# A decoder block on one core: relative scores laid out by query in scratch, and transfers of 100 rows cut in 96 and 4

## What was changed

The scratch tensor of relative scores was laid out as head in group, row (group of heads and batch), query and key. Now a row holds query, head in group and key. So the four heads of one query and one group of heads are one run of 400 numbers in it, where they were four of 100. A batch's load was four transfers, one for each head in group, each with 400 runs of 400 bytes; it is one now with 400 runs of 1,600 bytes. The tile in the core's memory has the order query, group, head, key, and VectorE's additions read it in four runs of 100 at a stride. The copies out of PSUM in the second stage permute query and head. Apart from that, transfers of 100 rows (relative scores, v, x, the store of x2) are issued as one of 96 rows and one of 4, and the last 82 rows of a batch's context as 80 and 2; the semaphore counts follow. The same is done where batch 0 is loaded ahead.

```diff
+PIECES = (slice(0, 96), slice(96, 100))
...
+def move(sp, dst, src, done):
+
+    for part in PIECES:
+        sp.dma_start(dst[part], src[part]).then_inc(done, DMA)
...
-        rel_d = dram("rel_scratch", (HP, P, T * T))
+        rel_d = dram("rel_scratch", (P, T * HP * T))
...
-        rs = sb("rs", [P, NS, HP, QS * T])
+        rs = sb("rs", [P, NS, QS, HP, T])
...
-                    sp.dma_start(rel_d[:, :, n * QS * T:(n + 1) * QS * T].rearrange("h p f -> p h f"),
-                                 rs[:, n % NS, :, :]).then_inc(st[n % NS], DMA)
+                    sp.dma_start(rel_d[:, n * QS * HP * T:(n + 1) * QS * HP * T],
+                                 rs[:, n % NS].rearrange("p q h k -> p (q h k)")).then_inc(st[n % NS], DMA)
...
-                copy(rs[:, n % NS, hs, o:o + QB * T], pr[:, hs, 0:QB * T]).then_inc(ok, 1)
+                copy(rs[:, n % NS, o:o + QB, hs, :],
+                     pr[:, hs, 0:QB * T].rearrange("p h (q k) -> p q h k", q=QB)).then_inc(ok, 1)
...
                 def load_rel(b):
                     if after(b, 1):
                         sp.wait_ge(add_ok, HG * b)
-                    for n in range(HP):
-                        heads = row(rel_d[n].rearrange("(o b) f -> b o f", b=B), b)
-                        sp.dma_start(rel[:, n * HG:(n + 1) * HG, :],
-                                     heads.rearrange("o (q k) -> q o k", q=T)).then_inc(ld_rel, DMA)
+                    heads = row(rel_d.rearrange("(o b) f -> b o f", b=B), b)
+                    move(sp, rel.rearrange("q o h k -> q o (h k)"), heads.rearrange("o (q f) -> q o f", q=T), ld_rel)
...
-                    sp.dma_start(vt[:], row(v_d, b)).then_inc(ld_v, DMA)
+                    move(sp, vt, row(v_d, b), ld_v)
...
-                    sp.dma_start(xin[:], row(x, b)).then_inc(ld_x, DMA)
+                    move(sp, xin, row(x, b), ld_x)
...
-                    sp.dma_start(cn[par][0:CR, CF, :], c[CF * P:C]).then_inc(ld_cn[par], DMA)
+                    for part in (slice(0, 80), slice(80, CR)):
+                        sp.dma_start(cn[par][part, CF, :], c[CF * P:C][part]).then_inc(ld_cn[par], DMA)
...
-                    sp.dma_start(row(x2_d, b), x2[:]).then_inc(st_x2, DMA)
+                    move(sp, row(x2_d, b), x2, st_x2)
...
-                            nc.vector.tensor_tensor(sc[:, h, :].rearrange("q h k -> q (h k)"), p_s[n][0:T, 0:HP * T],
-                                                    rel[:, h, :].rearrange("q h k -> q (h k)"), ALU.add).then_inc(add_ok, 1)
+                            nc.vector.tensor_tensor(sc[:, h, :], p_s[n][0:T, 0:HG * T].rearrange("q (o k) -> q o k", o=HG),
+                                                    rel[:, :, n, :], ALU.add).then_inc(add_ok, 1)
```

More of the change, by code:

```diff
@@ L493, in __init__ @@
         self.wo_raw = pair[:, 0:HG * D].rearrange("p (n d) -> p n d", d=D)
-        self.rel, self.sc = (pair[0:T, n * NH * T:(n + 1) * NH * T].rearrange("q (h k) -> q h k", h=NH) for n in (0, 1))
+        self.rel = pair[0:T, 0:NH * T].rearrange("q (o h k) -> q o h k", o=HG, h=HP)
+        self.sc = pair[0:T, NH * T:2 * NH * T].rearrange("q (h k) -> q h k", h=NH)
         self.nmax, self.sums, self.rsum = sb("nmax", [T, NH]), sb("sums", [T, NH]), sb("rsum", [T, NH])
@@ L513, in load_rel @@
         sp.wait_ge(self.wolo_ok, 1)
-        for n in range(HP):
-            heads = rel_d[n].rearrange("(o b) f -> b o f", b=B)[0]
-            sp.dma_start(self.rel[:, n * HG:(n + 1) * HG, :],
-                         heads.rearrange("o (q k) -> q o k", q=T)).then_inc(self.ld_rel, DMA)
+        heads = rel_d.rearrange("(o b) f -> b o f", b=B)[0]
+        move(sp, self.rel.rearrange("q o h k -> q o (h k)"), heads.rearrange("o (q f) -> q o f", q=T), self.ld_rel)
     def scores(self, pe, qt, kt, bank):
@@ L528, in add @@
     def add(self, dve, bank):
-        dve.wait_ge(self.ld_rel, HG * DMA)
+        dve.wait_ge(self.ld_rel, 2 * DMA)
         for n in range(HG):
@@ L532, in add @@
             dve.wait_ge(self.qk_ok, n + 1)
-            self.nc.vector.tensor_tensor(self.sc[:, h, :].rearrange("q h k -> q (h k)"), bank[0:T, n, 0:HP * T],
-                                         self.rel[:, h, :].rearrange("q h k -> q (h k)"), ALU.add).then_inc(self.add_ok, 1)
+            self.nc.vector.tensor_tensor(self.sc[:, h, :], bank[0:T, n, 0:HG * T].rearrange("q (o k) -> q o k", o=HG),
+                                         self.rel[:, :, n, :], ALU.add).then_inc(self.add_ok, 1)
     def peak(self, dve):
@@ L1098, in _ @@
                         sp.dma_start(first["memt"].rearrange("p g t -> p (g t)"), mem_d[0]).then_inc(sem("p3_ld_mem"), DMA)
-                        sp.dma_start(first["xin"], x[0]).then_inc(sem("p3_ld_x"), DMA)
+                        move(sp, first["xin"], x[0], sem("p3_ld_x"))
                         sp.wait_ge(st_v[0], DMA)
-                        sp.dma_start(first["vt"], v_d[0]).then_inc(sem("p3_ld_v"), DMA)
+                        move(sp, first["vt"], v_d[0], sem("p3_ld_v"))
                     if t == 17:
@@ L1109, in read_out @@
                 hs = slice(half * HALF, (half + 1) * HALF)
-                n, o = e // (QS // QB), e % (QS // QB) * QB * T
+                n, o = e // (QS // QB), e % (QS // QB) * QB
                 eng.wait_ge(r_ok, e + 1)
@@ L1372, in step @@
                         if move is load_x and left(i, 4):
-                            sp.wait_ge(st_x2, DMA * GB)
+                            sp.wait_ge(st_x2, 2 * DMA * GB)
                             norm.load(sp, g0)
@@ L1400, in step @@
                     if there(b):
-                        pool.wait_ge(ld_x, DMA * (b + 1))
+                        pool.wait_ge(ld_x, 2 * DMA * (b + 1))
                         nc.gpsimd.tensor_tensor(xin[:], xin[:], bo_row[:], ALU.add).then_inc(xb_ok, 1)
@@ L1504, in step @@
                     if there(b):
-                        dve.wait_ge(ld_rel, HG * DMA * (b + 1))
+                        dve.wait_ge(ld_rel, 2 * DMA * (b + 1))
                         for n in range(HG):
@@ L1532, in step @@
                         if after(b, 1):
-                            dve.wait_ge(st_x2, DMA * b)
+                            dve.wait_ge(st_x2, 2 * DMA * b)
                         nc.vector.tensor_tensor(x2[:], p_x2[0:T, :], xres[:], ALU.add).then_inc(x2_ok, 1)
@@ L1621, in attention @@
                 def attention(b):
-                    pe.wait_ge(ld_v, DMA * (b + 1))
+                    pe.wait_ge(ld_v, 2 * DMA * (b + 1))
                     if after(b, 2):
@@ L1678, in down @@
                             pe.wait_ge(x2_ok, b)
-                        pe.wait_ge(ld_cn[par], turn(b, par) * 2)
+                        pe.wait_ge(ld_cn[par], turn(b, par) * 3)
                     for c in part:
@@ L1833, in _ @@
                     weights.load(sp, n)
-                sp.wait_ge(sem("p3_st_x2"), DMA * B)
+                sp.wait_ge(sem("p3_st_x2"), 2 * DMA * B)
                 sp.wait_ge(router.ct_ok, 1)
@@ L1889, in _ @@
                 gelu(g, 0, 0)
-                act.wait_ge(sem("p3_st_x2"), DMA * B)
+                act.wait_ge(sem("p3_st_x2"), 2 * DMA * B)
                 gelu(g, 0, 1)
```

## What the kernel has to compute

```python
def attention(x):                      # 16 heads of 32, M and z give a global part
    q, k, v = proj(Wq), proj(Wk), proj(Wv)
    rel_pos = rel_emb[clip(i - j, -512, 512) + 512]          # (100, 100, 32)
    scores = einsum('bhqd,bhkd->bhqk', q, k)
    scores = scores + einsum('bhqd,qkd->bhqk', q, rel_pos)   # the relative scores
    attn = softmax(scores / sqrt(32))
    local = einsum('bhqk,bhkd->bhqd', attn, v)
    return (gate * local + (1 - gate) * global_part) @ Wo.T + bo

x = x + attention(layernorm(x))
x = x + gelu(layernorm(x) @ ctx.T) @ ctx                     # ctx: (32, 722, 512), one per batch
x = x + experts(layernorm(x))                                # 8 experts, 2 by router, hidden 256
```

## Where the time went without the edit

| | before |
|---|---|
| median of the runs | 1605.47 us |
| profiled execution's own time | 1601.29 us |
| its span | 1599.5 us |
| TensorE (PE) busy | 1499.5 us (94%) |
| VectorE (DVE) busy | 811.1 us (51%) |
| ScalarE (ACT) busy | 766.9 us (48%) |
| GpSimd (POOL) busy | 224.4 us (14%) |
| DMA packets, and those under 512 bytes | 170328, 60482 |

### Its profile

How to read it: one execution, slowest core, us unless ns; L and a number is a source line. 1 busy time by engine, 2 the same in 40 slices (tenths; PEclk the granted TensorE clock), 3 DMA queues, 4 the chain that set the end, 5 groups by cost and what they waited for, 6 DMA issues and landing times. The chain is left out here.

```text
span 1599.5 us, 27130 instructions
## 1 busy us (share of the span) xinstructions
PE 1499.5 (94%) x9291; PEld 1111.2 (69%) x9291; DVE 811.1 (51%) x1507; ACT 766.9 (48%) x2048; POOL 224.4 (14%) x306
## 2 busy tenths in 40 slices
PE   4999999995998999999999989899999999999998
PEld 4888887874555555555555545788888788888887
DVE  5767655554444444444444445565455454544444
ACT  3646563333776666666666663442322322223232
POOL 1000000002332222222223323310000000000000
PEclk9999998997999999999999999999999999999999
DMA  5444527986787888877777886412020100201010
GB/s 151 159 150 141 186 103 257 365 287 192 240 253 247 261 261 257 259 254 247 247 247 247 257 286 191 141 49 73 1 80 1 61 20 1 80 0 67 0 41 14
DMA packets 170328, 254.79 MB, mean 159 GB/s; under 512 B 60482, under 2 KB 89282, under 8 KB 170254
## 3 DMA queue, kind: packets, MB, share of 16 engines
q1 hardware_dynamic: 170254, 253.80, 49.1%
HBM read 187.41 MB, written 66.36 MB: 159 GB/s over the span
## 5 line engine op out<-in xcount | busy, mean ns | idle before, releaser
L1862 ACT ACTIVATE p_h_hi<-p_ph,p_b_col 128x512 fp32r<-128x512 f32 (+2 forms) x112 | 72.1, 643 | 295.7 <-PE p_ph L61 295.6
L1435 ACT ACTIVATE p_rel_sc<-p_rel_sc,p_nmax 100x100 f32<-100x100 f32 x496 | 179.9, 365 | 40.5 <-DVE p_nmax L1516 40.5
L1925 DVE SCALAR_TENSOR_TENSOR arena<-p_po,p_gts,arena 128x512 f32<-128x512 f32 x180 | 134.9, 750 | 112.9 <-PE p_po L61 112.3
L1684 PE MATMUL p_px<-p_cn,p_gt 128*100 128x512 f32 (+1 forms) x384 | 182.3, 612 | 0.1
L59 PE MATMUL p_ph<-p_xnt_hi,p_w_lo 128*128 128x512 f32 (+2 forms) x448 | 168.6, 376 | 7.2 <-PEq L1319 4.2
L1660 PE MATMUL p_pup<-p_ct,p_xnt 128*100 128x360 f32 (+1 forms) x512 | 164.3, 473 | 9.2 <-ACT p_xnt L1463 7.2
L60 PE MATMUL p_ph<-p_xnt_lo,p_w_hi 128*128 128x512 f32 (+2 forms) x448 | 165.8, 370 | 0.0
L61 PE MATMUL p_ph<-p_xnt_hi,p_w_hi 128*128 128x512 f32 (+2 forms) x448 | 165.7, 370 | 0.0
L59 PE MATMUL p_po<-p_w_hi,p_h_lo 128*128 128x512 f32 x400 | 156.8, 392 | 2.1 <-DVE p_h_lo L1899 2.1
L60 PE MATMUL p_po<-p_w_lo,p_h_hi 128*128 128x512 f32 x400 | 155.8, 390 | 0.0
L61 PE MATMUL p_po<-p_w_hi,p_h_hi 128*128 128x512 f32 x400 | 155.8, 390 | 0.0
(11 more groups left out here) (237 smaller groups left out, 2927.6 us busy)
## 6 DMA issues: line engine op xcount, KB each, us to landing
p_ct<-in_ctx_t SPq DMA_DIRECT2D x32, 1444.0 KB, 7.7
p_cn<-in_ctx_n SPq DMA_DIRECT2D x32, 1280.0 KB
rel_scratch<-p_rs SPq DMA_DIRECT2D x10, 2000.0 KB, 8.4
p_rel_sc<-rel_scratch SPq DMA_DIRECT2D x128, 156.2 KB
p_w_raw<-in_w SPq DMA_DIRECT2D x32, 256.0 KB, 2.9
p_xt<-in_x SPq DMA_DIRECT2D x8, 800.0 KB
xn_scratch<-p_xn SPq DMA_DIRECT2D x8, 800.0 KB
q_scratch<-p_q SPq DMA_DIRECT2D x8, 800.0 KB, 3.6
```

The costliest lines, as they stand in the source:

```text
L1435: last = nc.scalar.activation(sc[:, h, :], sc[:, h, :], ACT.Exp, bias=nmax[:, h:h + 1], scale=SCALE, accum_out=sums[:, h:h + 1])
L1684: last = nc.tensor.matmul(p_x2[0:T, :], gt[0:r, c, :], cn[par][0:r, c, :], start=c == 0, stop=c == CC - 1)
L1862: nc.scalar.activation(h_hi[:, slot(e, j), 0:n], p_h[j][:, 0:n], ACT.Gelu, bias=bias)
L1925: nc.vector.scalar_tensor_tensor(out=dst, in0=p_o[u % 3][:], scalar=gts[g.par][:, t, e:e + 1], in1=acc[:, t, :], op0=ALU.mult, op1=ALU.add ...
```

## Expected

TensorE was taken to set mixing's pace at some 19 us a batch, with idle time to remove: 1605.5 less 36.3 (30.6 GpSimd's scalings, 5.7 v) gives 1569, with a little from the clock 1568 us; range 1555 to 1590.

## Measured

Faster: a run takes 3.7% less time than it did.

The kernel after took 1546.9 us (median of 4 runs, 1544.37 to 1548.08), the kernel before 1604.73 us (median of 4 runs). The ratio is 0.963, with a 95% interval of 0.960 to 0.967: 58 us less, where 37 were forecast.

What follows compares the result with a forecast made beforehand.

Steps and rivals of the forecast that it cites:

- four extra issues a batch: SyncE's added small issues in mixing (v, x, x2, the context's tail): perhaps 2 us a batch, by 0.47 us for the context load's issue.
- The step that failed first: SyncE's queue in mixing: four relative loads in 400-byte runs take 9.88 us to issue; with 1,600-byte runs about 2.5 us.
- The route to TensorE: Mixing: late x delays GpSimd's bias addition, then its scalings, for which TensorE idles 30.6 us; v's load adds 5.7 us.
- The sum: TensorE's idle time in mixing: 30.6 us behind GpSimd's scalings plus 5.7 us for v, 36.3 us less.
- What was priced at nothing: VectorE's additions (0.57 us each) and the copies permuting heads move as many elements as before, so nothing was counted.
- The strongest way to slower: VectorE's additions in four runs cost double: 2.3 us more a batch, 1625 us; slower by over 1% had chance 0.04.

## Looking back

### Why the time fell by 58 us, and the forecast of 37 was too small

**The main cause is the cut of the context's tail, which the forecast counted only as one more issue.** Of the cuts it said that four extra issues a batch cost SyncE perhaps 2 us, and it gave them no gain. The last 82 rows of a batch's context (164 KB of some 4.7 MB that a batch moves) went as one transfer; now they go as 80 and 2. With that cut alone undone, the kernel after took 1609.4 us, no faster than the kernel before, which took 1605.9 us in the runs made beside it. With the new layout, that cut, and all transfers of 100 rows whole, it took 1558.8 us, where the layout with every transfer whole took 1643.2 us. So this line is worth some 62 us at one end and 84 us at the other, both in the new layout; in the old one it wasn't tried alone.

The mechanism, as far as the traces show it: the transfer of 82 rows lands on very few DMA engines. At the end of a batch with only the tail whole, the share of busy DMA engines fell to 0.13 to 0.16, close to 2 of 16 (0.125), and from 619 to 620 us two packets, never fewer, were in flight. The kernel before looks alike at this point of a batch: from 646 to 649 us, while SyncE was held at the relative loads, just two packets were in flight for over a third of the time, and most of those moved were pieces of 400 bytes. SyncE was held while most engines were idle: the tail's issue took 4,778 ns in the median with it whole, and 442 ns a piece after. (In the kernel before it took 446 ns; there SyncE was held at the relative loads and x.) What comes behind is late: with the tail whole GpSimd waited 398.3 us for x and TensorE 33.4 us for GpSimd, after 80.2 and 0.9 us. The Trainium skill, "DMA: Bandwidth & Descriptors", section "Why a DMA increments its semaphore by 16 and not by 1", states that a transfer uses the largest number of engines up to 16 that divides the slowest dimension of both its sides, 10 engines for 100 partitions. By that rule 82 rows use 2, and 80 or 96 use all 16; the shares near 0.13 agree, and so do shares of 0.61 and 0.62 from 602 to 606 us in the kernel with the new layout and every transfer whole. The same section of the Trainium skill states that on a queue such as SyncE's the lowest-numbered engines are taken, so that it would be the same two each time; the traces don't tell engines apart.

**Interaction.** The effects don't add up. The layout alone, every transfer whole, is 41 us slower than before, and the cuts alone are 44 us faster; with the cuts in place, the layout is worth another 12 us or so (1558.5 to 1546.9), and with the layout and the cut tail, the cuts of the 100 rows also bring some 12 us (1558.8 to 1546.9). In both of these kernels, what TensorE still waited for in mixing was mainly ScalarE's copy of the normed x (18.0 us with the cuts alone and 12.1 us with only the tail cut, 5.2 us after); why that wait shrinks wasn't followed up. Why the layout alone is slower than the old one with whole transfers isn't settled. The traces show only that SyncE, quick at the relative load (0.41 us), was then held at the context (3.56 us), the store of x2, the tail (5.17 us) and x, that GpSimd waited 446.9 us for x, and that TensorE's wait for GpSimd grew from 30.6 to 50.8 us.

**The step that failed first: that the queue is slow because of its four loads in runs of 400 bytes, 9.88 us to issue, and that with a quarter of the pieces they take 2.5 us.** The loads of 400-byte runs were where SyncE stood, not what held it. With the old layout and only the cuts, the same runs were issued in 3.65 us a batch. With the new layout and no cuts they were issued in 0.41 us, and the kernel took 1643.2 us. An issue that takes 9.5 us in mixing took 2.20 us for the same four loads at 371 us in the kernel before, where the DMA share of the microsecond ahead was 0.06:

```profile
371.03 2.20 SPq L1334 DMA_DIRECT2D p_rel_sc<-rel_scratch  x4
```

The forecast also took x to be late because it was issued behind these loads, at 616.00. But the x that GpSimd got at 610.38 had been issued at 595.98, ahead of the relative loads of that batch. It wasn't mainly its issue that was late, but its landing, 14.4 us behind its issue and 3.4 us in the kernel after.

**The route to TensorE was read rightly.** x is late at GpSimd, GpSimd at the transposes. The wait behind GpSimd went from 30.6 to 0.9 us and that for v from 5.7 us to none. But an earlier x alone wasn't worth it: with x loaded ahead of the context's rows in the kernel before, the wait for GpSimd vanished, that for v rose to 37.3 us, and the kernel took 1610.0 us. That the waits went as forecast was luck as to the cause: the layout, which was to remove the wait behind GpSimd, took it from 30.6 to 50.8 us when it stood alone, and the cut of the tail happened to be in the same diff.

**The sum counted idle time only, and missed a term.** TensorE's idle time in mixing fell by 33.8 us (56.3 to 22.5), near the 36.3 forecast. Its busy time fell too, by 15.9 us (574.4 to 558.5), for the same matmuls; the forecast had 1 us for this, put down to the clock. Two lines of TensorE in mixing before, then the same two after (busy us, mean ns):

```profile
L1684 PE MATMUL p_px<-p_cn,p_gt 128*100 128x512 f32 x320 | 154.8, 616 | 0.1
...
L1617 PE MATMUL p_ppt<-ident,p_rel_sc 100*100 100x100 f32 x504 | 61.4, 258 | 30.7 <-POOL p_rel_sc L1408 30.6
```

```profile
L1690 PE MATMUL p_px<-p_cn,p_gt 128*100 128x512 f32 x320 | 149.9, 600 | 0.1
...
L1623 PE MATMUL p_ppt<-ident,p_rel_sc 100*100 100x100 f32 x504 | 54.7, 251 | 2.3 <-ACT p_pt L1454 1.4 <-POOL p_rel_sc L1414 0.9
```

The transposes lose 6.7 us. Before, they stood in two groups of four with a wait ahead of each, 0.55 us a group; after, eight run on in 0.85 us. That is 0.25 us for each batch where this happened. The context product above loses 4.9 us and the score matmuls 4.2 us (94.4 to 90.2). For these the granted clock is the likely cause, seen in stretches of 10 us before (PE busy, clock, DMA share, GB/s):

```profile
530.00:540.00 10.00, 8.68 (x68) 0.92 0.70 186
540.00:550.00 10.00, 9.84 (x63) 0.91 0.92 314
760.00:770.00 10.00, 8.40 (x63) 0.85 0.72 217
...
800.00:810.00 10.00, 8.29 (x66) 0.83 0.78 246
```

After, every stretch of 10 us from 400 to 940 us had 1.00. A mean of 0.83 says that for a part of the stretch the clock was at the lower of its two levels, 1.2 and not 2.4 GHz. Summed over the stretches from 400 to 970 us, the kernel before lacks 9.4 us of full clock; that is an estimate of what the dips can cost at most, and fits the 9.1 us of these matmuls. The dips shown came in or right behind stretches in which TensorE was idle for 1.3 to 1.7 of 10 us, but not every such stretch had one: from 490 to 500 us TensorE was idle for 1.9 us, and the clock was 1.00 there and in the next stretch. So that fewer waits brought the clock back is likely, not shown. The forecast's miss in size is this term: 15.9 us of busy time, where it had 1.

**What was priced at nothing and cost nothing that shows.** The additions of VectorE with four runs at a stride took 0.57 us as before, and VectorE was busy 814.7 us against 811.1. The strongest way to slower, a doubled cost there, didn't come.

The remaining 4 us or so of the difference in span come from the first stage, which is the same code. The time of 1546.9 us lies under the low end of the range, 1555.

### What to carry to other kernels

Look at the row count of every transfer, the small ones first: here one of 82 rows, 3.5% of the bytes, cost 62 us of 1609. The sign of it in these traces was an issuing engine that is held for microseconds while the DMA share is near 0.13 to 0.6. A long issue tells where the issuer stood, not what filled the queue; compare it with the same issue in an empty queue. For a late load, compare its issue with its landing before calling the issue late. When the last wait in a chain is for data, see what else comes behind the same queue before pricing it, and price the busy time that the waits cost, too.

### What was not expected of the hardware

A long issue moves about: SyncE was held at the relative loads (9.5 us) in the kernel before and at the tail (5.17 us) and the context (3.56 us) with the layout alone. A layout that makes a transfer's runs four times longer, and takes the packets from 170,328 to 127,128, made the kernel 41 us slower so long as the tail and the transfers of 100 rows were whole. And with the cuts alone the kernel moved more packets than before (173,081) and still was 44 us faster: how the transfers were cut mattered more here than the number and the length of the packets.
